# Attention and sparse experts on one core: two score banks, reordered pieces, a smaller routing table, and shared last sums

## What was changed

Scores: parts below slot 20 with an odd number use the bank G_ps[1], free until the experts start, and are issued two slots ahead in place of one. Pieces of a and b: up to slot 20 they are issued before the output product of the slot (`attn`) and before the transpose x2, and the transpose of x moves from k = 2 to k = 1. Router: the logits are read from PSUM in place, and the softmax weights of all tiles are computed once, near the last slots. Table: kept in rows in place of blocks, with fewer operations. Layout: a partition holds neighbouring tokens, two a batch entry, so that loads and stores of x take 1 KB a row and the last loads 2 KB in place of 1 KB. Last sums: all eight loads are issued without a wait for buffers; for six of the eight tiles ScalarE scales the second result and GpSimd adds it, while VectorE adds the first; the stores move from ScalarE's queue to SyncE's, behind the loads.

```diff
-    x_t = x.rearrange("(t b) (s p) d -> t p (b s) d", b=BT, p=P)
-    out_t = out.rearrange("(t b) (s p) d -> t p (b s) d", b=BT, p=P)
+    x_t = x.rearrange("(t b) (p s) d -> t p b s d", b=BT, p=P)
+    out_t = out.rearrange("(t b) (p s) d -> t p b s d", b=BT, p=P)
-    results_t = results.rearrange("(t k p a) d -> t p k a d", k=KT, p=P, a=2)
+    results_t = results.rearrange("(t b p n) d -> t p b n d", b=BT, p=P, n=4)
...
+        def y_in(t):
+            return (y_a, y_b)[t // 4][:, t % 4, :, :, :]
...
             T_USES += [("r", s - F0)] if 0 <= s - F0 < PAIRS else []
-            T_USES += [("x", t + 1)] if k == 2 and t + 1 < NT else []
+            T_USES += [("x", t + 1)] if k == 1 and t + 1 < NT else []
+            T_USES += [PIECE[s]] if s in PIECE and s < F0 else []
             T_USES += [("x2", t - 1)] if k == 3 and 1 <= t <= NT else []
-            T_USES += [PIECE[s]] if s in PIECE else []
+            T_USES += [PIECE[s]] if s in PIECE and s >= F0 else []
...
+        def S_of(g):
+
+            return G_ps[1] if g % 2 == 1 and g < F0 else S_ps
...
             for n in range(3):
                 sp.wait_ge(S[f"y_saved{n}"], len(range(n, PAIRS, 3)) * 32)
+            sp.wait_ge(S["s_ready"], G)
             for t in range(NT):
-                if t >= 4:
-                    sp.wait_ge(S["sum_done"], t - 3)
-                sp.dma_start(y_in[:, t % 4, :, :, :], results_t[t]).then_inc(S[f"y_loaded{t % 4}"], 16)
+                sp.dma_start(y_in(t).rearrange("p (b s) a d -> p b (s a) d", b=BT), results_t[t]).then_inc(y_sem[t], 16)
+            for t in range(NT):
+                sp.wait_ge(out_sem[t], 1)
+                sp.dma_start(out_t[t], x_bs[:, t, :, :, :]).then_inc(S["stored"], 16)
             sp.wait_ge(S["stored"], NT * 16)
...
                 if k == 0:
                     pe.wait_ge(S["T_done"], T_AT["x", t] + 1)
                     pe.wait_ge(S["T_done"], T_AT["a", t // 2, 3] + 1)
-                wait(pe, "s_sub", g)
-                mm(S_ps[:, :], xT[:, t % 2, k * P:(k + 1) * P],
+                wait(pe, "s_sub", g if g > F0 else g - 1)
+                mm(S_of(g)[:, :], xT[:, t % 2, k * P:(k + 1) * P],
                    a_sb[:, t // 2 % 2, t % 2 * BT + k // 2, :, :].rearrange("p h j -> p (h j)"),
                    start=True, stop=True).then_inc(S["s_ready"], 1)
...
+            scores(1)
...
             def gate_up(j):
                 if j == 0:
                     pe.wait_ge(S["bias_loaded"], 32)
+                    pe.wait_ge(S["s_sub"], F0)
                     pe.wait_ge(S["wo_loaded"], 16)
...
             for s in range(SLOTS):
                 t, k = divmod(s, KT)
-                if s + 1 < G:
+                if s + 2 < F0:
+                    scores(s + 2)
+                if F0 <= s + 1 < G:
                     scores(s + 1)
...
-                if k == 2 and t + 1 < NT:
+                if k == 1 and t + 1 < NT:
                     x_T(t + 1)
+                if s in PIECE and s < F0:
+                    piece(*PIECE[s])
                 if 1 <= s <= G:
                     attn(s - 1)
                 if k == 3 and 1 <= t <= NT:
                     x2_T(t - 1)
-                if s in PIECE:
+                if s in PIECE and s >= F0:
                     piece(*PIECE[s])
...
             for s in range(SLOTS):
                 t, k = divmod(s, KT)
-                if k == 1 and 2 <= t <= NT + 1:
-                    top_exp(t - 2)
...
-                if k == 2 and t + 1 < NT:
+                if k == 1 and t + 1 < NT:
+                if s in PIECE and s < F0:
+                    piece_evac(*PIECE[s])
                 if k == 3 and 1 <= t <= NT:
                     x2T_evac(t - 1)
-                if s in PIECE:
+                if s in PIECE and s >= F0:
                     piece_evac(*PIECE[s])
                 if k == 2 and 1 <= t <= NT:
                     norm2(t - 1)
-
-            for t in range(NT):
-                act.wait_ge(S["sum_done"], t + 1)
-                act.dma_start(out_t[t], x_all[:, t, :, :]).then_inc(S["stored"], 16)
+                if s == SLOTS - KT:
+                    top_exp()
+
+            act.wait_ge(S["w_step"], 4)
+            for t in SHARED:
+                act.wait_ge(y_sem[t], 16)
+                for k in range(KT):
+                    last = nc.scalar.mul(y_in(t)[:, k, 1, :], y_in(t)[:, k, 1, :], w_all[:, t, k, 1:2])
+                last.then_inc(S["y_scaled"], 1)
...
+            for n, t in enumerate(SHARED):
+                pool.wait_ge(S["y_scaled"], n + 1)
+                pool.wait_ge(S["sum_half"], n + 1)
+                gp.tensor_tensor(x_all[:, t, :, :], x_all[:, t, :, :], y_in(t)[:, :, 1, :], ALU.add).then_inc(out_sem[t], 1)
...
             def max_sub(g):
-                s3 = S_ps[:, :].rearrange("p (h j) -> p h j", h=H)
+                s3 = S_of(g)[:, :].rearrange("p (h j) -> p h j", h=H)
...
             def route_top(t):
-                at = t * 3
+                at = t * 2
+                lg = R_ps[:, 0:KT * E].rearrange("p (k e) -> p k e", e=E)
                 dve.wait_ge(S["lg_ready"], t + 1)
-                V.tensor_copy(lg[:, :, :], R_ps[:, 0:KT * E].rearrange("p (k e) -> p k e", e=E)).then_inc(S["route_step"], 1)
+                for k in range(KT):
+                    last = V.max(top[:, t, k, :], lg[:, k, :])
+                last.then_inc(S["route_step"], 1)
                 dve.wait_ge(S["route_step"], at + 1)
                 for k in range(KT):
-                    last = V.max(top[:, k, :], lg[:, k, :])
+                    last = V.max_index(top_at[:, k, :], top[:, t, k, :], lg[:, k, :])
                 last.then_inc(S["route_step"], 1)
-                dve.wait_ge(S["route_step"], at + 2)
-                wait(dve, "top_exp", t)
-                V.tensor_tensor(top_d[:, :, :], top[:, :, :], top[:, :, 0:1].to_broadcast([P, KT, 8]), ALU.subtract
-                                ).then_inc(S["top_ready"], 1)
-                for k in range(KT):
-                    last = V.max_index(top_at[:, k, :], top[:, k, :], lg[:, k, :])
-                last.then_inc(S["route_step"], 1)
...
-            def route_w(t):
...
+            def weights_d():
+                V.tensor_tensor(top_d[:, :, :, :], top[:, :, :, :], top[:, :, :, 0:1].to_broadcast([P, NT, KT, 8]), ALU.subtract
+                                ).then_inc(S["top_ready"], 1)
+
+            def weights():
...
             def slots(t):
+
+                count = R_ps[0:1, 64 + KT * E:64 + (KT + 1) * E]
                 dve.wait_ge(S["rank_ready"], t + 1)
+                if t in STEPS:
...
-                    V.tensor_copy(cnt[:, :], R_ps[0:1, 64 + KT * E:64 + (KT + 1) * E]).then_inc(S["cnt_ready"], 1)
...
+                elif t in STEPS:
+                    V.tensor_scalar(n_blk[:, :], count, ROUND_P, ROUND_P, ALU.add, ALU.subtract).then_inc(S["cnt_ready"], 1)
...
             def table(t):
...
-                step(V.tensor_scalar(n_raw[:, :], cnt[:, :], 1.0 / P, (1.0 if last else -1.0) * 127.0 / 256.0, ALU.mult, ALU.add))
-                step(V.tensor_scalar(n_blk[:, :], n_raw[:, :], ROUND, ROUND, ALU.add, ALU.subtract))
-                V.tensor_tensor(d_done[:, :], done[:, 1:E + 1], done[:, 0:E], ALU.subtract)
+                    V.memset(d_done[:, :], 0.0).then_inc(S["done_zero"], 1)
+                    dve.wait_ge(S["done_zero"], 1)
                 step(V.tensor_tensor(avail[:, :], n_blk[:, :], done[:, 0:E], ALU.subtract))
-                V.tensor_tensor(d_raw[:, :], d_done[:, :], avail[:, :], ALU.subtract)
+                V.scalar_tensor_tensor(d_row[:, :], d_done[:, :], float(LIST), avail[:, :], ALU.add, ALU.subtract)
                 step(V.tensor_tensor(c_prod[:, :, :], upto[:, :, :], avail[:, :].unsqueeze(1).to_broadcast([1, E, E]), ALU.mult))
-                V.tensor_scalar(d_row[:, :], d_raw[:, :], float(P), float(LIST), ALU.mult, ALU.add)
                 step(V.tensor_reduce(c_blk[:, :], c_prod[:, :, :], AX_X, ALU.add))
...
-                step(V.tensor_reduce(t_exp[:, 0:n], p3, AX_X, ALU.add))
-                V.tensor_scalar(exp_at[:, n0:n1], t_exp[:, 0:n], float(E - 1), None, ALU.min).then_inc(S["table_ready"], 1)
                 V.tensor_tensor(c_left[:, :], avail[:, :], c_blk[:, :], ALU.subtract)
+                with nc.allow_low_precision(reason="small counts, exact"):
+                    pick = V.tensor_reduce(e_to, p3, AX_X, ALU.add)
+                if last:
+                    step(pick)
+                    V.tensor_scalar(exp_at[:, n0:n1], e_to, float(E - 1), None, ALU.min).then_inc(S["table_ready"], 1)
+                else:
+                    pick.then_inc(S["table_ready"], 1)
+                    dve.wait_ge(S["table_ready"], 2 * t - 1)
                 step(V.tensor_reduce(t_sum[:, 0:n], t_prod[:, 0:n, :], AX_X, ALU.add))
-                V.tensor_scalar(c_take[:, :], c_left[:, :], float(n), 0.0, ALU.add, ALU.max)
```

(114 more changed lines are left out.)

20 lines of the change are left out of this document (8 added, 12 removed).

## What the kernel has to compute

```python
# x (16, 256, 128), context (16, 64, 96); 8 heads of 64
q = (layernorm(x) @ Wq);  k = context @ Wk;  v = context @ Wv
attn = softmax(q k^T * 64 ** -0.5)                 # per batch entry and head
x = x + (attn @ v) @ Wout + bout
r = layernorm(x)                                   # 4096 tokens
probs = softmax(r @ W_router)                      # 8 experts
top_p, top_i = top_k(probs, 2);  top_p = top_p / (sum(top_p) + 1e-8)
gate = silu(r @ W_gate[e] + b_gate[e]);  up = r @ W_up[e] + b_up[e]
x = x + sum over the two chosen e of top_p * ((gate * up) @ W_out[e] + b_out[e])
```

## The kernel as it stood

| | before |
|---|---|
| time, median of 3 runs | 359.2 us (356.22 to 363.17) |
| the profiled execution: its time, its span | 354.83 us, 353.0 us |
| busy TensorE, VectorE | 274.4 us (78%), 215.0 us (61%) |
| busy ScalarE, GpSimd | 170.5 us (48%), 202.9 us (57%) |
| mean granted TensorE clock | 0.95 of full speed |
| HBM read, written | 18.15 MB, 11.64 MB |

### Its profile

How to read it: one execution, slowest core, us unless ns; L and a number is a source line. 1 busy time by engine, 2 the same in 40 slices (tenths; PEclk the granted TensorE clock), 3 DMA queues, 4 the chain that set the end, 5 groups by cost and what they waited for, 6 DMA issues and landing times.

```text
span 353.0 us, 6405 instructions
## 1 busy us (share of the span) xinstructions
PE 274.4 (78%) x1440; PEld 187.9 (53%) x1440; DVE 215.0 (61%) x828; ACT 170.5 (48%) x325; POOL 202.9 (57%) x239
## 2 busy tenths in 40 slices
PE   4987887988778779989998977989577999994000
PEld 4754564655456546655665755666354667663000
DVE  0436776878797893878587676574523233332396
ACT  2244546364533657975979655655133354542000
POOL 4102666486848756456876687777777546456000
PEclk9999999999999999999999999999899899998555
DMA  7008795825040431240252132141333332110696
GB/s 192 17 0 209 198 205 156 226 69 130 30 104 24 110 92 42 59 114 30 68 127 70 33 112 69 48 124 58 88 109 98 95 88 79 32 35 24 209 305 200
DMA packets 49257, 35.99 MB, mean 102 GB/s; under 512 B 6626, under 2 KB 46200, under 8 KB 49221
## 3 DMA queue, kind: packets, MB, share of 16 engines
q1 hardware_dynamic: 40644, 25.05, 27.8%
q0 software_dynamic: 4352, 8.43, 7.6%
q10 hardware_dynamic: 4224, 2.10, 2.0%
HBM read 18.15 MB, written 11.64 MB: 84 GB/s over the span
## 4 chain that ended last, share of the span: by engine, by line
PE 40%; DVE 19%; issue 10%; DMA 9%; ACT 8%; POOL 5%; SPq 5%; DVEq 2%; POOLq 0%; ACTq 0%
PE G_ps L487 9%; PE O_ps L403 6%; PE Y_ps L506 4%; PE S_ps L380 4%; PE T_ps L497 3%; PE T_ps L367 3%; PE T_ps L370 3%; DMA b_sb<-bs 3%; DVE x_all L987 3%; DVE x_all L982 2%; POOL expert_rows_scratch L722 2%; PE T_ps L477 2%; POOL token_rows_scratch L739 2%; DMA expert_rows_scratch<-xn_b,slot 2%; SPq L247 2%
## 5 line engine op out<-in xcount | busy, mean ns | idle before, releaser
L739 POOL DMA_INDIRECT token_rows_scratch<-y_sb,xr x72 | 71.2, 988 | 35.5 <-issue 19.6
L487 PE MATMUL G_ps<-wgu,xrT 128*128 x144 | 71.4, 620 | 0.0
L713 POOL TENSOR_TENSOR probs<-probs,r_inv 128x512 f32<-128x512 f32 x32 | 33.6, 1051 | 45.4 <-DVE r_inv L829 45.0
L938 DVE TENSOR_TENSOR h_sb<-G_ps,g_act 128x256 f32<-128x256 f32 x72 | 29.0, 422 | 41.5 <-ACT g_act L616 41.3
L403 PE MATMUL O_ps<-b_sb,pT 128*128 128x128 f32 x256 | 36.1, 284 | 12.0 <-ACT pT L576 12.0
L506 PEld LDWEIGHTS Y_ps<-wo,hT 128*128 128x128 f32 x288 | 37.2, 192 | 14.9 <-issue 14.2
L621 ACT COPY hT<-T_ps 128x512 f32<-128x512 f32 x36 | 21.0, 584 | 49.6 <-PE T_ps L497 49.6
L403 PEld LDWEIGHTS O_ps<-b_sb,pT 128*128 128x128 f32 x256 | 31.2, 191 | 21.3 <-ACT pT L576 16.4
L948 DVE TENSOR_TENSOR y_sb<-Y_ps,bo_all 128x128 f32<-128x128 f32 x72 | 17.7, 286 | 36.8 <-issue 28.7
L506 PE MATMUL Y_ps<-wo,hT 128*128 x288 | 38.1, 275 | 1.1 <-DVE y_sb L948 1.1
L722 POOL DMA_INDIRECT expert_rows_scratch<-xn_a,slot x32 | 32.8, 1024 | 6.6 <-issue 6.3
(11 more groups left out here) (140 smaller groups left out, 449.4 us busy)
## 6 DMA issues: line engine op xcount, KB each, us to landing
xr<-expert_rows_scratch SPq DMA_DIRECT2D x72, 64.5 KB, 1.9
b_sb<-bs SPq DMA_DIRECT2D x32, 128.0 KB
y_in<-token_rows_scratch SPq DMA_DIRECT2D x8, 512.0 KB, 5.1
x_all<-in_x_dram SPq DMA_DIRECT2D x8, 256.0 KB, 4.4
xn_b<-xn_a SPq DMA_DIRECT2D x8, 256.0 KB, 2.7
out_dram<-x_all ACTq DMA_DIRECT2D x8, 256.0 KB, 4.3
token_rows_scratch<-y_sb,xr POOLq DMA_INDIRECT x72
wgu<-in_L_ffn_W_gate_dram SPq DMA_DIRECT2D x8, 128.0 KB, 3.3
```

What stands on the lines that cost most here:

```text
L487: mm(G_ps[i][:, :], xrT[:, j % 2, i * P:(i + 1) * P], wgu[:, bass.ds(expert[2 * j + i], 1), :].rearrange("p a m -> p (a m)"), start=True, ...
L713: gp.tensor_tensor(probs[:, g % 4, :, :], probs[:, g % 4, :, :], r_inv[:, g % 2, :].unsqueeze(2).to_broadcast([P, H, J]), ALU.mult).then_i ...
L739: gp.indirect_dma_start(results, bass.IndirectOffsetOnAxis(ap=xr[:, j % NXR, i, D:ROW].bitcast(U32), axis=0), y_sb[:, j % 3, i, :], None, ...
L938: V.tensor_tensor(h_sb[:, j % 2, i, :], G_ps[i][:, M:2 * M], g_act[:, i, :], ALU.mult).then_inc(S["h_done"], 1)
```

## Measured

Faster: a run takes 5.5% less time than it did.

| | before | changed |
|---|---|---|
| time, median | 358.15 us (356.22 to 363.17, 4 runs) | 338.72 us (336.34 to 341.67, 4 runs) |
| ratio | | 0.945, 95% interval 0.936 to 0.954 |
| the profiled execution: its time, its span | 354.83 us, 353.0 us | 339.05 us, 337.3 us |
| busy TensorE, VectorE, GpSimd | 274.4, 215.0, 202.9 us | 271.9, 202.1, 213.7 us |
| mean granted TensorE clock | 0.950 | 0.941 |

The change is 19.4 us (5.4%) faster. The prediction's 347.2 us was too high by 8.5 us; its range of 338 to 354 holds the time, near its lower end.

A forecast was written before the change was run, and what follows sets the result against it. Bounds taken: TensorE's copy waits in attention, VectorE from 85 to 129 us, GpSimd's scatters, DMA in the tail. 7 + 1 + 3 + 2.5 + 2 = 15.5 us, less 3.5: 12 off 359.2, 347.2 us, range 338 to 354.

The forecast's parts named there:

- The pieces ahead of the output product: Attention: a 0.87 us matmul of a or b fills most of TensorE's wait for copied probabilities; 17 waits x 0.4 = 7 us.
- the next limit: Attention: normalised probabilities or scores now and then take over as what TensorE waits for, so 7 us, not 12.
- The second score bank: Attention: VectorE starts ahead of a slow slot; its 17.3 us of score waits mostly overlap TensorE's, so only 1 us.
- VectorE's shorter routing work: From 85 to 129 us VectorE is the limit; fewer table operations, weights and logits copy save 3 us over two tiles.
- the 1.5 us forecast for it: Last table: TensorE waits 3.58 us for h_sb behind VectorE; 1.5 us of gain granted.
- The stretch held by GpSimd's scatters: From 160 to 250 us, scatters back to back, none removed: 1 us granted, plus 1.5 us at the last table.
- The strongest rival: GpSimd's scatters set everything from 60 us on, DMA holds the tail: about 355 us; chance of within 2%: 0.19.
- The tail: Final sums, 332 to 350 us: VectorE sums without a gap but DMA is full; 2 us gained, more if 2 KB packets run faster.
- The stores queued behind the loads: End of kernel: stores behind all loads on one queue could eat the tail's gain; adding their 7 us, near 362 us.
- shared slack: Whole kernel: together with the fixed pace of GpSimd's scatters, takes some 3.5 us off the 15.5 us sum.

## Review

### Why the prediction was right in most stages, wrong at the tail, and too small in the sum

**The main cause.** The time fell from 358.15 to 338.72 us because in attention, up to about its 20th of 32 parts, TensorE and VectorE stopped waiting in turn: that part of the trace shrank by 12.0 us, out of 15.7 us between the two profiled executions (2.9 more lie before it and vary from run to run, 2.1 come after it, 1.3 are given back at the end). Three parts of the change make the 12.0 us together: the pieces of a and b ahead of the output product, the second score bank, and less routing work on VectorE. Taking any one of them out of the changed kernel cost 3.2 to 3.8% of the time before (ratio to the kernel before 0.984 without the new order, 0.981 with one bank, 0.979 with the old routing work, against 0.945 and 0.947 with all three). On the chip of these three runs the kernel that had all three parts, with only the last sums as before, took 336.18 us, 9.0 to 13.2 us less than they did. The new order put alone into the kernel before gave nothing that can be measured in the time (0.998, 0.989 to 1.006). Two smaller edits, the transpose of x one slot earlier and the new layout of tokens, stayed in the three runs, and neither was put back by itself; with the pieces back behind the product nothing was left of the 6.8 us up to the 13th part, so they bring nothing there without the new order.

**The pieces ahead of the output product, put at 7 us: right in the mechanism, and in size only with the other parts.** The step said that a piece, 0.87 us of TensorE's work, fills TensorE's wait for the copied probabilities, and that now and then the next limit takes over. The wait fell from 12.0 to 2.4 us, and up to the 13th part of attention, where no table is worked out yet, the trace is 6.8 us shorter. With the pieces put back behind the product the wait was 12.7 us and that stretch took 54.3 us, against 53.7 us before the change: everything was lost. But the order is necessary for these 6.8 us, not enough: alone it saved 3.5 us of them. It took TensorE's wait for the copy down to 0.5 us, and in its place TensorE waited 6.9 us for the normalised probabilities (2.3 us before) and 4.0 us for the score bank.

**The second score bank, put at 1 us: too small.** The step took VectorE's waits for scores (17.3 us) to overlap TensorE's wait, so that one cure would do for both. They do not. With one bank and all else changed, VectorE waited 14.8 us for scores (5.0 us with two), up to the 13th part the trace was 2.6 us longer, and the kernel took 345.21 us, by the ratios a loss of 3.4% of the time before. In its profile the clock fell between the 13th and 21st part, so only the 2.6 us are free of that. Once TensorE no longer stands still for the copy, VectorE's maximum over the scores still waits for a product issued only one slot ahead; issued two slots ahead, into a second bank, it mostly does not.

**VectorE's shorter routing work, put at 3 us over two tiles: right in the trace, small against the times.** Between the 13th and 21st part, with two tables in it, the trace shrank by 5.2 us, and 3.1 us of that came back with the old router weights and table, at full clock in both. With them the kernel took 347.88 us, a loss of 3.2%; its profiled run also lost 3.9 us where no routing runs and the clock fell, and 3.7 us behind the 21st part, which no run divides further. At the last table TensorE's wait fell from 3.58 to 2.05 us, which is the 1.5 us forecast for it, and it was 3.24 us with the old table.

**The stretch held by GpSimd's scatters, put at 2.5 us with the last table: right.** The step granted the change little here, as GpSimd scatters back to back. From the 21st part of attention to the last scatter it took 195.5 us in place of 197.6 us. The strongest rival, that the scatters set the pace and the earlier attention is only waited away, falls: the 12 us gained in front arrived at the last scatter whole.

**The tail, put at 2 us of gain: wrong, it cost 1.3 us.** The step held the DMA engines for the limit, 6.3 MB at 313 GB/s. With loads in packets of 2 KB in place of 1 KB, and stores of 1 KB in place of 512 B, they moved 385 GB/s at the same share of 1.05, and were idle from 328 to 331 us, so they were not the limit. The adding was, and sharing it with GpSimd hardly shortened it: from the first sum to the end of the last it took 17.4 us, in place of 17.9 us before the change and 17.9 us with every sum on VectorE again and the new loads kept. For GpSimd's first add took 3.07 us in place of 1.3 us beside VectorE's sums, and then four sums of VectorE that take 1.14 us took 4.14 us beside GpSimd's adds. The Trainium skill, "SBUF — State Buffer", section "Who interferes with whom", says that a VectorE instruction with two SBUF inputs contends with a GpSimd instruction that reads SBUF, and calls the contention an exclusive lock. By that rule the two take turns, and the trace agrees: both operands of these sums lie in SBUF, and each of three sums took 1.34 us, the length of an add.

The loss itself came after the adding, in a term that the step did not have. GpSimd's closing instruction (DRAIN) ended 4.3 us after its last add, at 337.07 us, when the last store had been in since 334.9 us, and the kernel ends only behind it. With every sum on VectorE GpSimd's DRAIN was over 20 us before the end. Counted from the last scatter, the stores were in after 25.6 us with the sums shared, 26.5 us with all on VectorE and 26.3 us before the change; the kernel ended after 28.0, 26.9 and 26.7 us. So sharing gained 0.9 us at the stores, and GpSimd's closing took more than that back. The stores queued behind the loads, which the prediction feared, cost nothing that shows: the last store was in 2.2 us after the last add.

**Why 347 and not 339.** The terms before any discount were 7, 1, 3, 2.5 and 2, which is 15.5 us. Measured in the trace they came to 12.0 (for 7 + 1 + 3), 2.1 and -1.3, which is 12.8 us. The prediction took 3.5 us off for shared slack and for the pace of GpSimd's scatters, and so had 12 us, close to 12.8. That is luck: neither reason shows, since attention brought 1.0 us more than its terms and the stretch of the scatters what it was given, and the discount stood in for the tail, which missed by 3.3 us. The 8.5 us between forecast and time are then these: 0.8 us in the stages, 2.9 us of the variable first stretch, 3.7 us by which the profiled executions lie closer together than the medians (354.83 and 339.05 us against 358.15 and 338.72 us), and 1.1 us because the time before was taken as 359.2 us and came to 358.15 with a fourth run. No run here assigns the 3.7 us to a stage.

### What to carry to other kernels

When TensorE waits for a copy out of PSUM between two products of its own, put an independent product of about the copy's length there; then look at once for what waits next, since two or three limits that alternate (here the copy, the scores, VectorE's small operations) pay in full only when all are relieved. A part that brings nothing alone can still be needed for the whole, so judge it by taking it out of the full change as well as by adding it alone. Before work is moved from VectorE to GpSimd, see whether VectorE's instructions there read two operands in SBUF and GpSimd's read SBUF too: here they took turns, and little was won. And do not give GpSimd the last work of a kernel without counting its closing, 4.3 us here, against 2.2 us for a store to land.

### What the runs showed of the hardware that was not expected

GpSimd's closing DRAIN ended 4.3 us after GpSimd's last instruction in all eight profiled executions, whether that was an add or a scatter. It costs nothing where other engines work on, and 2.1 us where GpSimd has the last add.

A GpSimd add that found VectorE in a run of sums did not get its turn after the next sum. It took 3.07 us in place of 1.3 us, which is 1.8 us or about six sums of 0.28 us, while VectorE's twelve sums around it kept their full pace (3.23 us). It ended 1.1 us after that run of sums did, in both groups of adds. Where VectorE had more sums, the two then alternated: three sums of about 1.34 us each, beside the rest of that add and the next two. So the first wait was long and the later turns were short; why, is not shown.

The granted clock fell in the middle of dense TensorE work: to 0.55 from 100 to 110 us in the kernel with only the order of the pieces changed, TensorE busy for 20.17 of the 24 us from 80 to 104 us and for 8.85 of those 10 us. That is the lower of its two levels, 1.2 GHz, for nearly all of the 10 us. The changed kernel ran its 13th to 21st part in 39.2 us with the full clock and in 44.6 us in an execution with dips (0.90 to 0.93 from 80 to 110 us, 0.56 from 110 to 120 us). A stage of one profile can thus be off by 5 us with the same code, and stages should be compared only where both clocks read 1.00.
